# Kernelised attention, first loop: GpSimd halves the squares three times instead of once, and the key's scaling goes into its subtraction

### Which function is being tuned?

```python
def softmax_kernel(data, P, is_query):
    dn = data.shape[-1] ** (-0.25)
    ratio = P.shape[0] ** (-0.5)
    dd = jnp.einsum('bhnd,md->bhnm', dn * data, P)
    diag = (jnp.sum(data * data, axis=-1) * 0.5 * dn * dn)[..., None]
    if is_query:
        mx = jnp.max(dd, axis=-1, keepdims=True)
    else:
        mx = jnp.max(dd)
    return ratio * (jnp.exp(dd - diag - mx) + EPS)

q, k, v = (proj(Wq), proj(Wk), proj(Wv))
qp = softmax_kernel(q, P, is_query=True)
kp = softmax_kernel(k, P, is_query=False)
```

### What was edited?

After the first halving (512 elements a partition) GpSimd adds again within each head, from 32 to 16 columns (256 elements) and from 16 to 8 (128 elements), each waiting for the one before. VectorE sums 8 columns per head instead of 32. For the key, the product with 0.5 DN DN is no longer an operation of its own: one scalar_tensor_tensor multiplies the sum by -0.5 DN DN and adds the folded product.

```diff
--- before.py
+++ after.py
@@ -742,6 +742,8 @@
             for k, q in enumerate(first_norm):
                 q.bank = bank("norm", k)
 
+            SUMMED = DH // 8
+
             with nc.Block() as block:
                 @block.sync
                 def _(sp):
@@ -775,9 +777,15 @@
 
                     def halve(t):
                         for m, sq in (("q", sq_q), ("k", sq_k)):
-                            lower, upper = (heads(sq[:, t % 2, :], DH)[:, :, a:a + DH // 2] for a in (0, DH // 2))
                             need(pool, loop["squared_" + m], done(t))
-                            pool.tensor_tensor(lower, lower, upper, ALU.add).then_inc(loop["halved_" + m], 1)
+                            width = DH
+                            while width > SUMMED:
+                                width //= 2
+                                lower, upper = (heads(sq[:, t % 2, :], DH)[:, :, a:a + width] for a in (0, width))
+                                half = pool.tensor_tensor(lower, lower, upper, ALU.add)
+                                if width > SUMMED:
+                                    pool_chain.link(half)
+                            half.then_inc(loop["halved_" + m], 1)
 
                     first_norm[0].root(pool)
                     x_low_part(0)
@@ -908,7 +916,7 @@
                         need(dve, loop["ddq_ready"], done(t))
                         top = c.mark(dve.tensor_reduce(small[:, 1, :], heads(ddq, M), AX.X, ALU.max))
                         need(dve, loop["halved_q"], done(t))
-                        dve.tensor_reduce(small[:, 0, :], heads(sq_q[:, u, :], DH)[:, :, 0:DH // 2], AX.X,
+                        dve.tensor_reduce(small[:, 0, :], heads(sq_q[:, u, :], DH)[:, :, 0:SUMMED], AX.X,
                                           ALU.add).then_inc(loop["summed_q"], 1)
                         c.need(top)
                         need(dve, loop["summed_q"], done(t))
@@ -922,14 +930,13 @@
                             dve.tensor_reduce(kmax[:, NT + o:NT + o + 1], ps[:, bank("other", o), :], AX.X,
                                               ALU.max).then_inc(other_max, 1)
                         need(dve, loop["halved_k"], done(t))
-                        dve.tensor_reduce(small[:, 3, :], heads(sq_k[:, u, :], DH)[:, :, 0:DH // 2], AX.X,
+                        dve.tensor_reduce(small[:, 3, :], heads(sq_k[:, u, :], DH)[:, :, 0:SUMMED], AX.X,
                                           ALU.add).then_inc(loop["summed_k"], 1)
                         need(dve, loop["ddk_ready"], done(t))
                         c.mark(dve.tensor_reduce(kmax[:, t:t + 1], ddk, AX.X, ALU.max))
                         need(dve, loop["summed_k"], done(t))
-                        c.link(dve.tensor_scalar(small[:, 4, :], small[:, 3, :], 0.5 * DN * DN, None, ALU.mult))
-                        dve.tensor_tensor(heads(kf[:, t, :], M), heads(ddk, M), per_head(small[:, 4, :], M),
-                                          ALU.subtract).then_inc(loop["shifted_k"], 1)
+                        dve.scalar_tensor_tensor(heads(kf[:, t, :], M), per_head(small[:, 3, :], M), -0.5 * DN * DN, heads(ddk, M),
+                                                 ALU.mult, ALU.add).then_inc(loop["shifted_k"], 1)
                         if t in APPLY_AFTER:
                             first_norm[APPLY_AFTER[t]].apply_dve(dve)
                         if t in STATISTICS_AFTER:
```

### Where does the old version spend its time?

The page is one execution under the profiler, slowest core; times in us unless marked ns, Lnnn a source line. Parts: engine busy times, 40 slices in busy tenths (PEclk is TensorE's granted clock), DMA queues, the critical chain, the costliest instruction groups (busy, mean ns, idle before and its releaser), DMA issues. The chain is left out here.

```text
span 768.4 us, 9007 instructions; the slowest of 8 cores (757.0 to 768.4 us)
## 1 busy us (share of the span) xinstructions
PE 621.5 (81%) x2843; PEld 369.2 (48%) x2843; DVE 523.4 (68%) x923; ACT 365.4 (48%) x654; POOL 318.1 (41%) x316
## 2 busy tenths in 40 slices
PE   8885668697677769796159999999999699996767
PEld 5653366464466657463102333333332367674456
DVE  3998577756899947655367888888883454566644
ACT  3653425444000006353316777777778474554263
POOL 1652582473888624474533101101012146553434
PEclk7999768898788856798657999999999889998678
DMA  8200320000000000001790000000000000000000
GB/s 273 66 0 22 96 32 0 1 0 1 0 1 0 1 0 1 0 1 29 243 254 26 2 3 2 2 2 2 3 1 3 1 0 1 1 0 1 0 1 7
DMA packets 13234, 20.72 MB, mean 27 GB/s; under 512 B 4188, under 2 KB 7156, under 8 KB 13060
## 3 DMA queue, kind: packets, MB, share of 16 engines
q1 hardware_dynamic: 12612, 18.06, 9.0%
q10 hardware_dynamic: 576, 2.10, 0.9%
HBM read 15.73 MB, written 4.42 MB: 26 GB/s over the span
## 5 line engine op out<-in xcount | busy, mean ns | idle before, releaser
L611 DVE TENSOR_REDUCE d_mx<-ps 128x1 f32<-128x1024 f32 x128 | 150.6, 1218 | 50.1 <-PE ps L494 48.2
L591 ACT ACTIVATE d_prob<-ps 128x512 f32<-128x512 f32 x256 | 138.3, 601 | 42.0 <-PE ps L512 41.9
L494 PE MATMUL ps<-d_kst,d_qst 128*128 128x512 bf16 x256 | 73.5, 409 | 19.0 <-DMA d_kst<-d_stack_k 16.1
L512 PE MATMUL ps<-d_qst,d_kst 128*128 128x512 bf16 x256 | 78.1, 386 | 0.7 <-DVE d_mx L611 0.5
L1243 PE MATMUL ps<-g_xcut,cut_g 128*128 128x512 f32 (+1 forms) x288 | 68.8, 383 | 2.8 <-ACT g_gate L1338 2.7
L524 PE MATMUL ps<-d_prob,d_values 128*32 128x512 f32 x512 | 68.2, 605 | 1.8 <-ACT d_prob L591 0.5
L473 POOL TENSOR_TENSOR d_mxh<-d_mx,d_minus_one 128x8 bf16<-128x8 f32 x16 | 3.2, 201 | 153.2 <-DVE d_mx L611 153.2
L1229 POOL TENSOR_TENSOR g_hid_cut<-g_hid,g_hid_cut 128x512 fp32r<-128x512 f32 (+1 forms) x44 | 48.7, 1116 | 33.7 <-ACT g_hid_cut L1352 33.7
L1243 PE MATMUL ps<-f_xcut,cut_f 128*128 128x512 f32 x216 | 62.0, 440 | 0.0
L1243 PEld LDWEIGHTS ps<-g_xcut,cut_g 128*128 128x128 f32 x288 | 52.0, 207 | 14.0 <-issue 5.5
L512 PEld LDWEIGHTS ps<-d_qst,d_kst 128*128 128x128 bf16 x256 | 20.5, 97 | 72.2 <-ACT d_prob L591 62.3
(11 more groups left out here) (326 smaller groups left out, 1226.2 us busy)
## 6 DMA issues: line engine op xcount, KB each, us to landing
d_qst<-d_stack_q SPq DMA_DIRECT2D x8, 256.0 KB, 6.4
d_kst<-d_stack_k SPq DMA_DIRECT2D x16, 128.0 KB, 6.9
d_g_loaded<-in_g_cut ACTq DMA_DIRECT2D x4, 512.0 KB, 6.9
pf_f_loaded<-in_f_cut SPq DMA_DIRECT2D x1, 1728.0 KB, 8.7
d_stack_q<-d_parts_q SPq DMA_DIRECT2D x6, 256.0 KB, 3.4
d_stack_k<-d_parts_k SPq DMA_DIRECT2D x6, 256.0 KB, 3.9
x<-in_x SPq DMA_DIRECT2D x4, 256.0 KB, 9.4
d_g_loaded<-in_g_cut SPq DMA_DIRECT2D x2, 512.0 KB, 4.5
```

The lines of the kernel that those rows point to most:

```text
L494: last = pe.matmul(ps[:, MX + 2 * a + c, :], qst[:, n, tile * P:(tile + 1) * P], kst[:, a, n, c * CH:(c + 1) * CH], start=True, stop=True)
L512: pe.matmul(ps[:, score_bank(e), :], kst[:, a, n, j * P:(j + 1) * P], qst[:, n, h * HALF:(h + 1) * HALF], start=True, stop=True).then_inc( ...
L591: act.activation(prob[:, j % 4, i, :], ps[:, score_bank(e), :], ACT.Exp).then_inc(exp_done, 1)
L611: dve.tensor_reduce(mx[:, u % 2, k:k + 1], ps[:, MX + 2 * a:MX + 2 * a + 2, :].rearrange("p b n -> p (b n)"), AX.X, ALU.max).then_inc(redu ...
```

### How fast was the old version?

| what | value |
|---|---|
| time, median of 3 | 793.99 us (778.41 to 795.15) |
| span of the profiled execution, slowest core | 768.4 us |
| spans of the 8 cores | 757.0 to 768.4 us |
| busy in the whole span: PE, DVE, ACT, POOL | 81%, 68%, 48%, 41% |
| busy in 44 to 51 us: PE, DVE, ACT, POOL | 5.83, 6.83, 6.09, 5.70 us of 7 |
| busy in 51 to 58 us: PE, DVE, ACT, POOL | 5.64, 6.79, 2.17, 3.09 us of 7 |
| the low part of x on GpSimd (L773), x4 | mean 1269 ns |
| the norm's root on GpSimd (L225), 128x4, x16 | mean 1051 ns |

### What did the forecast say?

VectorE bounds the first loop before; after, GpSimd's 48.3 us of work takes back VectorE's 10 us gain, the loop again ending near 72 us. With -1 to +3 us remaining, the forecast was 794 us, range 779 to 799 us.

### Faster or slower?

The edit cost 0.57% of the run time.

| | before | after |
|---|---|---|
| median of the device times, 22 runs each | 794.32 us | 796.47 us |
| ratio after / before, 95% interval | | 1.0057 (1.0032 to 1.0083) |
| span of core 4 in the profiled execution | 768.1 us | 772.5 us |

The ratio is worth about 4.4 us (0.0057 x 777 us): a small slowing, inside the 2%, and the time lies inside the range.

What follows compares the result with a forecast made beforehand.

Steps and rivals of the forecast that it cites:

- the 2%: Whole kernel: time within 2% of before, chance 0.87; faster by over 2% 0.05, slower by over 2% 0.08.
- That the gain on VectorE is taken back on GpSimd: First loop: VectorE saves 1.25 us a tile, 10 us in all, but GpSimd's added work takes it back.
- the balance: Whole kernel: what remains after GpSimd takes back VectorE's 10 us, put at -1 to +3 us.
- The durations: First loop: GpSimd additions 1.28, 0.73, 0.43 us, 2.65 us with links; VectorE's sum 0.28 us, merged subtraction near 0.69 us.
- The rival by which narrow additions cost as much as the wide one: GpSimd's halvings at 1.28 us each take 61 us; time 811 us; chance of slower by over 2% 0.08.
- With no idle time: GpSimd in the first loop: 48.3 us of work from 21.4 us, ending at 69.7 us at best, without waits.
- Behind its last halving stand ... 2 to 2.5 us: Loop's end: sum, last key product's maximum and subtraction follow GpSimd's last halving, 2 to 2.5 us; end near 72 us.

### Why was the prediction right in its outcome, and what it missed?

The main cause of the measured slowing (ratio 1.0057, about 4.4 us): the three halvings make GpSimd, not VectorE, the engine that sets the pace of the loop, its last halving ends 5.5 us later (51.9 us after its first one began, 46.4 before), and the maximum over all partitions, which also runs on GpSimd, started about 5.6 us behind that last halving in both kernels. With the halvings cut from three to one and the merged subtraction kept, the kernel took 0.9959 of the time before, and the maximum started 2.3 us earlier than before; with the three halvings alone it started 5.4 us later and the ratio was 1.0084. So the loss is the halvings', and the merge is no part of it.

**That the gain on VectorE is taken back on GpSimd: right, but the balance was too low.** The prediction expected 10 us less on VectorE, but 48.3 us of work on GpSimd from 21.4 us on, so that -1 to +3 us would remain. More than the gain was taken back: the balance was 4.4 us (2.5 to 6.4), above the +3. The time of 796.47 us lay 2.5 us over the 794 us forecast and inside the range, which was wide enough to hold the miss. GpSimd was without a gap up to the end of the seventh tile: core 4 ran its halvings and in-between work from 21.79 to 64.01 us. VectorE, which had waited 0.5 us for the query's halvings in the whole loop, now waited 5.8 us for them and 1.9 us for the key's.

**The durations: right.** Three halvings were put at 1.28, 0.73 and 0.43 us with links, 2.65 us together and 42.4 us for sixteen; the timelines show 42.4 us (1.29, 0.75 and 0.46 us, and under 0.1 us for each link). The sum of 128 elements was put at 0.28 us and took 278 and 281 ns; the merged subtraction was put at 0.69 us and took 677 ns. The rival by which narrow additions cost as much as the wide one (811 us) did not come: they took 753 and 462 ns.

**"With no idle time" on GpSimd: this term was mis-sized.** The sum held zero for waits and said only that a wait would add directly. On core 4 GpSimd waited 3.91 us for the squares of the last tile; over the cores 3.0 to 4.8 us. The kernel before shows such a wait at the same place, 4.46 us on core 4 and 2.9 to 4.5 us over the cores. It cost little there, since VectorE set the pace and waited only 0.49 us for the halving behind it; in a sum that makes GpSimd the bound it had to stand. The chain behind it: TensorE's key product of tile 6 takes the bank that tile 6's own query product leaves, since three products of the other batch's keys stand between them in a ring of four. That bank is freed by the query's shift, which waits for GpSimd's halving of tile 6's query. Only then can TensorE compute tile 7's query, ScalarE square it and GpSimd go on. TensorE on core 4, the twelve matmuls behind that shift, before and after:

```profile
62.58 3.07 PE L811 MATMUL ps<-cut_f,pf_x_cut 128*128 128x512 f32 x12 [1.22 <-DVE pf_qshift L918]
63.48 4.58 PE L819 MATMUL ps<-cut_f,pf_x_cut 128*128 128x512 f32 x12 [3.30 <-DVE pf_qshift L926]
```

With the eight products of the other batch placed 2, 2, 4 in the last three tiles instead of 1, 3, 4, everything else as in the changed kernel, the wait fell to 0.28 us, the last halving ended 47.9 us after the first began (the sum without waits gave 48.3 us), 4.0 us earlier than in the changed kernel, and the ratio was 1.0014 (0.9997 to 1.0030). So some three quarters of the loop's 5.5 us went with this wait; the other 1.5 us is GpSimd's own work, now longer than the 46.4 us in which it kept pace with VectorE before. The placement was not tried in the kernel before, so what it is worth there is not shown. A part of the wait is TensorE's clock. The busy times and the granted clock (the third number from the end of each row) of core 4 after:

```profile
57.00:60.00 3.00, 2.90 (x13) 1.86 (x11) 2.73 (x6) 1.54 (x2) 2.92 (x4) 1.00 0.00 0
60.00:63.40 3.40, 0.18 (x1) 0.00 (x0) 1.77 (x4) 0.00 (x0) 3.17 (x5) 1.00 0.00 0
63.40:66.00 2.60, 2.52 (x8) 2.04 (x9) 2.60 (x7) 0.00 (x0) 0.53 (x2) 0.73 0.03 6
66.00:68.00 2.00, 2.00 (x6) 1.52 (x6) 0.61 (x2) 1.02 (x1) 0.08 (x1) 0.50 0.01 4
```

The columns are the stretch and its length, then busy us of TensorE, its weight loads, VectorE, ScalarE and GpSimd, the clock, and the DMA's share and rate. TensorE stood almost idle for 3.4 us (0.18 us busy), then the granted clock was 0.73 in mean over 2.6 us and 0.50, the lower level of 1.2 GHz, over the next 2 us. The twelve matmuls took 4.58 us in place of 3.07 us, and 4.5 to 5.4 us on seven of the eight cores. On core 5, where the clock stayed at 1.00, they took 3.08 us and GpSimd's wait was 3.0 us, the shortest of the eight.

**"Behind its last halving stand ... 2 to 2.5 us": too short.** The prediction let the loop end with VectorE's last subtraction, 2 to 2.5 us behind GpSimd's last halving. On core 4 VectorE's last result came 3.3 us behind the last halving (73.25 to 76.52), because VectorE takes four maxima of the other batch (2.48 us), of which the prediction named none, ahead of the key's sum. And the end was not VectorE's: the maximum began at 78.82 us. GpSimd's queue shows its configuration being changed right after the last halving, at 73.2 us (the rows of the maximum's line, core 4 after, minimum, median and maximum ns, first and last start):

```profile
L800 POOLq MODIFY_POOL_CONFIG  x2: 3/3/3, 73.2 to 73.2; - x2
L800 POOL PARTITION_ALL_REDUCE pf_gmax<-pf_kmax x1: 378/378/378, 78.8 to 78.8; - x1
```

The maximum starts 5.4 to 6.3 us behind the last halving on all eight cores of all eight kernels profiled, never less. The Trainium skill, "GPSIMD Engine Reference", section 2.1 "Instruction dispatch", says that the first call to a freshly loaded kernel of GpSimd pays a load of about 6 us, with no instruction of its own in the profile. The 5.4 to 6.0 us in the seven kernels where VectorE's result was there in time agree with it; that such a load fills this gap is read from the queue's row and not tested. Before the change the gap ran almost wholly beside VectorE's last maxima: the maximum came 5.6 us behind the last halving and only 0.3 to 0.8 us behind VectorE. After it, VectorE's last result came 3.5 us later than before and the maximum 5.5 us later, so 2.0 us of the loop's loss are this gap coming out from behind VectorE. That GpSimd's last halving sets the end, and not VectorE, was shown by taking the last tile's key halvings from GpSimd and giving VectorE the whole sum, 1.21 us instead of 0.28: VectorE's last result came 0.5 us later than in the changed kernel, and the maximum still started 1.7 us earlier, now 0.14 us behind VectorE.

**Why halving less did not simply gain.** With two halvings and the merge GpSimd had only 33.8 us of halving and VectorE's last result came 1.7 us before that of the kernel before, but the ratio was 1.0000 (0.9988 to 1.0013): GpSimd waited 3.5 to 5.1 us for the last tile's squares over the cores, its last halving ended no earlier than before, and the maximum stood some 5.6 us behind it. With the placement 2, 2, 4 added, the wait fell to 1.4 us and the same kernel took 0.9950 (0.9933 to 0.9967) of the time before. So the order in the ring kept this gain away; that VectorE's 1.7 us were lost to the gap behind the last halving is read from the timelines, as no run removed the gap here. The merge with a single halving, in the old placement, took 0.9959 (0.9939 to 0.9979), the same within the intervals: no gain in time from halving twice is shown. What stays open is the exact share of the loop's 5.5 us that reaches the end of the program; 4.4 us (2.5 to 6.4) is what the ratio allows.

### What carries over to other kernels?

Work moved from a bound engine to an idle one is to be laid out in time there, with the other work of that engine and with the ring of buffers that ties its progress to its own next input: the sum of durations gives only the case without waits, and here the wait was worth most of the loss. A wait that the trace already shows on the idle engine, harmless there, is to be put into the sum when that engine becomes the bound. Look at what the relieving engine does next after the loop: here the maximum over the partitions started about 5.6 us behind that engine's last operation, though its data had been there for 2.3 us. And measure the cheap half of a change by itself: here the merged subtraction alone gave about 3 us.

### What did the runs show of the hardware?

- The all-partition maximum on GpSimd (0.38 us) started no sooner than 5.4 us behind the GpSimd operation ahead of it, and the first tensor_scalar after it, with a memset between them that ran at once, waited 11.2 us before the change and 11.5 us after it on core 4, with no wait for another engine in the profile.
- A small operation of VectorE whose operands all lie in SBUF (128x16) took 0.17 us with GpSimd idle and up to 0.96 us (core 4 after, last tile) beside GpSimd's additions, and 1.29 us before the change; the mean of the one behind the query's sum was 646 ns before and 766 ns after the change. The operations of VectorE that read PSUM, and its sums, did not stretch. The Trainium skill, "SBUF — State Buffer", section "SBUF: two separate sides", tells of a shared pair of ports that a VectorE operation of certain kinds, such as one with two inputs in SBUF beside a GpSimd operation that reads SBUF, or a GpSimd operation holds for its whole instruction while the other waits; the 0.17 and 0.96 us agree. What these stretches cost in the whole was not measured by itself.
